# Feed-forward joined to the attention block: batches 0 to 11 woven with the last attention group

### What does this kernel compute?

```python
h = _layernorm(x) * (1 + ca) + sa
x = x + ga * attention(h)            # per head and chunk of 128 tokens:
    G = Kc.T @ Kc + RIDGE_EPS * I;  W = solve(G, Kc.T @ Vc)
    for _ in range(2): U, _ = qr(W @ U)      # the subspace, rank 8
    S_new = 0.9 * S + U @ (U.T @ W);  out = 0.125 * (Qc @ S_new)
h = _layernorm(x) * (1 + cb) + sb
x = x + gb * ffn(h)                  # fp4_linear quantises both operands in blocks of 16
    hid = silu(fp4_linear(h, w_gate)) * fp4_linear(h, w_up)      # 352 wide
    y = fp4_linear(hid, w_down)
```

### Which lines change?

The feed-forward pass is gone as a program of its own; its work is in the attention pass, now `main_pass`, in SBUF that the last group no longer needs. In the last group TensorE weaves the subspace with batches 0 to 4 of the gate and up products and 0 to 3 of the down product, and the output with the rest of batches 4 to 11. Batches 12 to 15 follow by themselves. The prepared input rows stay in SBUF (`hx`), and `s_h` is gone; the last group's attention output is not stored and loaded again. Loads of input rows are issued earlier. The transposed input, the gate and the up results have one buffer each where they had two, and products pass through the ring of eight banks.

```diff
-            if ahead < 0:
-                e.kept_free()
...
+        def last_group(e, g):
+            e.schur_return(g)
+            e.assemble(g)
+            e.kept_free()
+            woven(e, (e.subspace(g), SUBSPACE_UNITS),
+                  (chain(e.turn_rows(), ffn(e, ("g", 0), ("g", 1), ("d", 0), ("g", 2), ("d", 1), ("g", 3), ("d", 2), ("g", 4), ("d", 3))),
+                   3 + 5 * GATE_UNITS + 4 * DOWN_UNITS))
+            e.wk_free()
+            steps = [(kind, b + (kind == "g")) for b in range(GB_N, EARLY) for kind in "gd"]
+            steps.remove(("g", EARLY))
+            woven(e, (e.output(g), OUTPUT_UNITS), (ffn(e, *steps), 7 * GATE_UNITS + 8 * DOWN_UNITS))
+            straight(ffn(e, ("g", EARLY)))
+            for b in range(EARLY, B):
+                if b + 1 < B:
+                    straight(e.gate_up(b + 1))
+                straight(e.down(b))
...
 TensorE
+            def gate_up(self, b):
+                if b % GB_N == 0:
+                    self.pe.wait_ge(hidden.ready, b // GB_N + 1)
+                bank = self.u.fill()
+                for t in range(NC):
+                    last = nc.tensor.transpose(bank[:, t * P:(t + 1) * P], hx[b // GB_N % 2][:, b % GB_N, t], ident[:])
+                self.done(last)
+                m = self.u.mark()
+                yield
...
+                self.u.need(m)
+                for t in range(NC):
+                    for i in range(2):
+                        bank = self.u.fill()
+                        last = nc.tensor.matmul(bank[:, 0:FI], ht[:, t], w_gu[:, i], start=True, stop=True)
+                        self.done(last)
+                    yield
+            def down(self, b):
+                self.pe.wait_ge(hhq_ok, b * 2 + 2)
+                for k, (at, n) in enumerate(FI_CHUNKS):
+                    bank = self.u.fill()
+                    for t in range(NC):
+                        last = nc.tensor.transpose(bank[0:n, t * P:(t + 1) * P], hh[b % 2][:, t, at:at + n], ident[:])
+                    self.done(last)
...
 ScalarE, gate_up
+                if b >= 1:
+                    self.act.wait_ge(hh_ok, b)
...
 SyncE
+                sp.wait_ge(gram_free, 1)
+                sp.wait_ge(saved, 16 * GB_N * (G - 1))
+                for n in range(2):
+                    hidden.load_x(sp, n, s_x1)
+                    hidden.load_md(sp, n, s_mod)
                 tail(G - 2)
                 load_xnt(G - 1)
...
 VectorE
                 schur(G - 1)
-                for n in range(G - 1):
-                    hidden.vector(dve, ch, n, n % 2, passed)
+                for n in range(2):
+                    hidden.vector(dve, ch, n, 2, hx[n], passed)
+                for b in range(GB_N):
+                    quantise(b)
+                    if b:
+                        finish(b - 1)
+                hidden.vector(dve, ch, 2, 4, hx[0], passed)
                 orthogonalise(G - 1)
+                for b in range(GB_N, EARLY):
+                    quantise(b)
+                    finish(b - 1)
+                dve.wait_ge(x1_ok, B + 1)
+                dve.wait_ge(hidden.used, 2)
+                hidden.vector(dve, ch, G - 1, 3, xc[:].rearrange("p (b t) d -> p b t d", t=NC), passed)
+                finish(EARLY - 1)
+                for b in range(EARLY, B):
+                    quantise(b)
+                    if b > EARLY:
+                        finish(b - 1)
+                finish(B - 1)
```

More of the change, by code:

```diff
@@ L21 @@
 from contextlib import ExitStack
+from itertools import chain
 import numpy as np
@@ L126 @@
 class HiddenInput:
-    SETS_LINKS = GB_N * NC + 1
     def __init__(self, nc, sem, x, md, step, small, nhalf):
@@ L148, in __init__ @@
         self.amax, self.scale, self.inv, self.raw, self.mv, self.rstd, self.nm = views
-        self.loaded = [sem(f"hidden_in{i}") for i in range(len(x))]
+        self.loaded = [sem(f"hidden_in{i}") for i in range(2)]
         self.stat_ok, self.rstd_ok, self.pool_chain = sem("hidden_stat"), sem("hidden_rstd"), sem("hidden_pool")
-        self.ready, self.stored = sem("hidden_ready"), sem("hidden_stored")
-    def load(self, sp, n, i, s_x1, s_mod):
+        self.ready, self.used = sem("hidden_ready"), sem("hidden_used")
@@ L155, in load, with load_x @@
+    def load_x(self, sp, n, s_x1):
         at = slice(n * GB_N, (n + 1) * GB_N)
[L156 to L171, removed]
+        sp.dma_start(self.x[n % 2], s_x1[at].rearrange("b p c d -> p b c d")).then_inc(self.loaded[n % 2], 16)
+    def load_md(self, sp, n, s_mod):
+        at = slice(n * GB_N, (n + 1) * GB_N)
+        sp.dma_start(self.md[n % 2], s_mod[at, SB:CB + 1, :].partition_broadcast(P)).then_inc(self.loaded[n % 2], 16)
@@ L172, in vector, with pool @@
+    def pool(self, pool, n):
+        pool.wait_ge(self.stat_ok, GB_N * (n + 1))
+        rsqrt_on_pool(self.nc, pool, self.rstd, self.mv[:, :, :, 1], self.nhalf, self.pool_chain, n).then_inc(self.rstd_ok, 1)
+    def vector(self, dve, ch, n, loads, src, passed):
+        V, x, md = self.nc.vector, self.x[n % 2], self.md[n % 2]
+        dve.wait_ge(self.loaded[n % 2], 16 * loads)
         for b in range(GB_N):
-            token_stats(self.nc, ch, x[:, b], self.raw[:, b], self.mv[:, b], self.stat_ok, passed)
@@ L174, in vector @@
-        dve.wait_ge(self.rstd_ok, k + 1)
+            token_stats(self.nc, ch, src[:, b], self.raw[:, b], self.mv[:, b], self.stat_ok, passed)
+        dve.wait_ge(self.rstd_ok, n + 1)
         ch.link(V.scalar_tensor_tensor(self.nm, self.mv[:, :, :, 0], -1.0, self.rstd, ALU.mult, ALU.mult))
@@ L177, in vector @@
             for t in range(NC):
-                last = V.tensor_scalar(x[:, b, t], x[:, b, t], self.rstd[:, b, t:t + 1], self.nm[:, b, t:t + 1], ALU.mult, ALU.add)
+                last = V.tensor_scalar(x[:, b, t], src[:, b, t], self.rstd[:, b, t:t + 1], self.nm[:, b, t:t + 1], ALU.mult, ALU.add)
         ch.link(last)
@@ L777, in need, with main_pass @@
             self.eng.wait_ge(self.emptied, self.base + mark)
-def attention_pass(nc, Wq, Wk, Wv, Wo, w_gate, w_up, w_down, s_mod, s_c, s_xnt, s_base, s_x1, s_wgu, s_wdn, s_h):
+def main_pass(nc, Wq, Wk, Wv, Wo, w_gate, w_up, w_down, s_mod, s_c, s_xnt, s_base, s_x1, s_wgu, s_wdn, out):
     with ExitStack() as ctx:
@@ L840, in attention_pass, with region @@
         pool_chain, dve_chain, passed = sem("pool_chain"), sem("dve_chain"), sem("passed")
-        free, kept_free = (x.rearrange("p q c -> p (q c)") for x in (gram, kept))
-        n_x, n_md = GB_N * NC * D, GB_N * 2 * D
+        def region(x, *shapes):
+            flat = x.rearrange("p q c -> p (q c)") if len(x.shape) == 3 else x
+            at, views = 0, []
+            for shape in shapes:
+                n = int(np.prod(shape))
+                v = flat[:, at:at + n]
+                at += n
+                if len(shape) == 2:
+                    v = v.rearrange("p (t d) -> p t d", d=shape[1])
+                if len(shape) == 3:
+                    v = v.rearrange("p (b t d) -> p b t d", t=shape[1], d=shape[2])
+                views.append(v)
+            assert at <= flat.shape[1]
+            return views
@@ new lines, in main_pass @@
+        tokens, wide = (NC, D), (NC, FI)
+        hx = region(gram, (GB_N, NC, D), (GB_N, NC, D))
+        hmd = [region(blocks[:, i], (GB_N, 2, D))[0] for i in (0, 2)]
+        w_in, w_in_down, y0, hht_, x2 = region(kept, (2 * NW, D), (FI,), tokens, (NW, NC * P), tokens)
+        hht = hht_.rearrange("p k (t m) -> p k t m", m=P)
+        y1, ht = region(blocks[:, 4], tokens, tokens)
+        x0, x1 = region(blocks[:, 6], tokens, tokens)
+        sg, up, w_gu, gb0, gb1, gb2, ga3 = region(scaled[:], wide, wide, (2, FI), (1, D), (1, D), (1, D), (1, D))
@@ L845, in attention_pass @@
+        hh0, hh1, w_dn, q_amax, q_scale, q_inv, base1 = region(work[:], wide, wide, (NW, D), (NC * NBI,), (NC * NBI,), (NC * NBI,), tokens)
+        base2, base3 = region(wk[:], tokens, tokens)
+        hh, ys, xs, gb = [hh0, hh1], [y0, y1], [x0, x1, x2], [gb0, gb1, gb2]
+        bases = [base_in[:], base1, base2, base3]
+        gas = [ga[:]] + [m[:].rearrange("p (u d) -> p u d", u=1) for m in minus] + [ga3]
         small = [c[:].rearrange("p c d -> p (c d)") for c in cg]
         small_at = lambda at, n: small[at // BANK][:, at % BANK:at % BANK + n]
-        hidden = HiddenInput(
-            nc, sem, [x[:, 0:n_x].rearrange("p (b t d) -> p b t d", t=NC, d=D) for x in (free, kept_free)],
-            [free[:, n_x + i * n_md:n_x + (i + 1) * n_md].rearrange("p (b v d) -> p b v d", v=2, d=D) for i in range(2)],
-            outer_all[:], small_at, nhalf[:])
@@ L851, in attention_pass @@
-        gram_free, kept_read, nhalf_ok = sem("gram_free"), sem("kept_read"), sem("nhalf_ok")
+        hidden = HiddenInput(nc, sem, hx, hmd, outer_all[:], small_at, nhalf[:])
+        gram_free, kept_read, wk_read, nhalf_ok = sem("gram_free"), sem("kept_read"), sem("wk_read"), sem("nhalf_ok")
```

(213 more changed lines are left out.)

202 lines of the change are left out of this document (2 added, 200 removed).

### What did one profiled run look like?

How to read it: one execution, slowest core, us unless ns; L and a number is a source line. 1 busy time by engine, 2 the same in 40 slices (tenths; PEclk the granted TensorE clock), 3 DMA queues, 4 the chain that set the end, 5 groups by cost and what they waited for, 6 DMA issues and landing times. The chain is left out here.

```text
span 1635.9 us, 48649 instructions
## 1 busy us (share of the span) xinstructions
PE 996.0 (61%) x19646; PEld 785.3 (48%) x19646; DVE 1289.8 (79%) x3840; ACT 637.2 (39%) x1355; POOL 225.4 (14%) x152
## 2 busy tenths in 40 slices
PE   2335900693477899677899767744650363477775
PEld 1333600552366667566667656633540351355554
DVE  5884499679996798996798998793689403999997
ACT  3553600362244456344566334522330141143432
POOL 3551001001111003211003211014000012000000
PEclk9975955797698899797999897986795695699998
DMA  2654100001000001200001100001321004122220
GB/s 71 183 172 156 52 0 0 16 21 33 3 3 3 4 16 35 92 4 4 4 21 45 65 4 4 25 13 62 96 92 34 2 15 130 40 63 63 63 63 26
DMA packets 58201, 73.42 MB, mean 45 GB/s; under 512 B 4512, under 2 KB 32880, under 8 KB 57984
## 3 DMA queue, kind: packets, MB, share of 16 engines
q1 hardware_dynamic: 57984, 70.38, 13.7%
HBM read 44.61 MB, written 25.76 MB: 43 GB/s over the span
## 5 line engine op out<-in xcount | busy, mean ns | idle before, releaser
L1596 DVE TENSOR_TENSOR a_outer<-a_blocks 128x512 f32<-128x512 f32 (+19 forms) x608 | 309.3, 542 | 11.7
L1604 DVE TENSOR_TENSOR a_blocks<-a_blocks,a_outer 128x512 f32<-128x512 f32 (+19 forms) x608 | 304.1, 533 | 0.8
L1181 ACT ACTIVATE a_work<-a_bank 128x512 f32<-128x512 f32 x192 | 110.2, 603 | 215.7 <-PE a_bank L945 177.3
L1519 POOL TENSOR_TENSOR a_root<-a_recip,a_half 128x32 f32<-128x32 f32 (+2 forms) x24 | 91.6, 3818 | 699.4 <-DVEq L1619 692.6
L945 PE MATMUL a_bank<-a_ident,a_blocks 128*128 128x128 f32 x256 | 37.3, 315 | 168.7 <-DVE a_blocks L1655 167.0
L892 PE MATMUL a_bank<-a_wk,a_cg 128*128 128x512 f32 x256 | 118.5, 607 | 0.0
L945 PEld LDWEIGHTS a_bank<-a_ident,a_blocks 128*128 128x128 f32 x256 | 36.4, 202 | 169.4 <-DVE a_blocks L1655 127.3
L1181 ACT ACTIVATE a_xb<-a_bank 128x512 f32<-128x512 f32 x112 | 63.4, 596 | 104.9 <-PE a_bank L1080 63.2
L963 PE MATMUL a_bank<-a_solve,a_work 32*32 32x64 f32 x4096 | 57.3, 243 | 70.0 <-issue 56.4
L973 PE MATMUL a_bank<-a_solve,a_minus 128*128 128x256 f32 x256 | 89.7, 511 | 1.2 <-issue 0.2
L963 PEld LDWEIGHTS a_bank<-a_solve,a_work 32*32 32x32 f32 x4096 | 48.1, 112 | 77.0 <-issue 75.7
(11 more groups left out here) (210 smaller groups left out, 2345.2 us busy)
## 6 DMA issues: line engine op xcount, KB each, us to landing
f_x<-in_L_attn_x SPq DMA_DIRECT2D x16, 256.0 KB, 3.1
s_xnt<-f_xt SPq DMA_DIRECT2D x16, 256.0 KB, 2.1
s_c<-f_cm SPq DMA_DIRECT2D x16, 256.0 KB, 2.3
s_base<-f_base SPq DMA_DIRECT2D x16, 256.0 KB, 2.8
a_cg<-s_c SPq DMA_DIRECT2D x16, 256.0 KB, 2.7
a_cc<-s_c SPq DMA_DIRECT2D x16, 256.0 KB, 3.5
a_xnt<-s_xnt SPq DMA_DIRECT2D x16, 256.0 KB, 4.4
a_base_in<-s_base SPq DMA_DIRECT2D x16, 256.0 KB, 2.6
```

The source lines that it names most:

```text
L1181: nc.scalar.activation(out, view, ACT.Copy, scale=scale).then_inc(emptied, 1)
L1519: nc.gpsimd.tensor_tensor(root[:, :, a:b], recip[:, :, a:b], half[:, :, a:b], ALU.pow).then_inc(roots_ok, 1)
L1596: return ch.inc(V.tensor_tensor(product, bcast(column, 2, area.shape[2]), bcast(row, 3, area.shape[3]), ALU.mult))
L1604: return ch.inc(V.tensor_tensor(area, area, product, ALU.add))
```

### How long did it take before?

| | |
|---|---|
| time, median of 3 runs | 1638.16 us (1635.64 to 1641.49) |
| time of the profiled execution | 1637.69 us |
| its span | 1635.9 us |
| mean granted TensorE clock | 0.833 |
| VectorE busy | 1289.8 us (79%) |
| TensorE busy | 996.0 us (61%) |
| ScalarE busy | 637.2 us (39%) |
| VectorE idle before the feed-forward pass prepares group 3 | 83.9 us |

### What happened to the run time?

Faster: a run takes 3.5% less time than it did.

The changed kernel takes 1580.14 us (median, 1578.16 to 1582.86) against 1638.56 us of the kernel before, run beside it: a ratio of 0.9645, 95% interval 0.9619 to 0.967. The profiled execution spans 1576.5 us; the one of before spanned 1635.9.

The account below looks back on a forecast made before the run. VectorE was taken to set the time where the change acts, TensorE in the output stretch. Walking VectorE's work from 1122 us through 1188, 1252, 1318, 1458 and 1504 gave 1570, trimmed to 1565 us, range 1538 to 1592.

Parts of the forecast that it names:

- Two groups of input rows take 33 us each: VectorE, free at 1122 us, prepares two groups of input rows at 33 us each, reaching 1188.
- Batches 0 to 3 with 10 us of lateness: Feed-forward batches beside TensorE's subspace work: 54 us, with TensorE late by an estimated 10, reaching 1252.
- Group 2 and the orthogonalisation: On VectorE, preparing group 2 takes 33 us and the orthogonalisation about 33, reaching 1318.
- Output with eight batches: Last group's output with eight batches: TensorE 125 us against VectorE's 108, estimated 140 for blocking, reaching 1458; last rows 5 later.
- The preparation of the last rows: VectorE prepares the last rows in 33 us; the first gate and up products, overlapping nothing, add 8, reaching 1504.
- Three batches and the end: Three batches at 13.6 us and 25 from the last one's start to the span's end, reaching 1570.
- estimates of lateness a little less: Final adjustment of the whole sum: slightly smaller lateness estimates turn 1570 into the stated 1565 us.
- The way to the other side: Stream waits idle TensorE, its clock falls to 0.50, the output's 125 us become 250, time about 1680; chance of slower 0.03.

### Why was the prediction right, and where a step missed?

The forecast was 1565 us, faster, between 1538 and 1592; measured were 1580.14 us against 1638.56. The direction and the mechanism held. **The main cause of the measured gain is that feed-forward work of VectorE now runs while TensorE solves the last attention group:** with both weaves undone and all else of the change kept, the kernel took 1612.08 us (0.9882 of before, where the full change has 0.9645), and the stretch from the end of the last factorisation to the end (the last part) was 493.5 us where the change has 457.0 and the kernel before 513.7. The weave of the output is worth 24.1 us of that and the weave of the subspace 10.1, each undone alone. The rest, 20.2 us, comes with the other parts of the change, of which none was undone alone. The waits in the traces put 18.1 of it down to input rows that are loaded before VectorE wants them: 32.44 us of waiting for a load went, and 14.3 us behind GpSimd's queue came.

The steps, in the order of VectorE's work:

- "Two groups of input rows take 33 us each", 66 in all, counted from the end of the factorisation. This is the step that failed. It took 80.2 us (1119.5 to 1199.7). The loads were in time, as forecast, but the first preparation needs a power on GpSimd, and GpSimd's list had the combine of group 2 before it: VectorE waited 17.68 us where the later ones are 3.40. With the combine moved forward that wait was 3.4 us and the last part 17.0 us shorter, 14.3 of them in this step. The row of the kernel before from which the 33 us were read showed the preparation only when that queue was empty.
- Batches 0 to 3 with 10 us of lateness, 64 us: 63.3 (1199.7 to 1263.0). Right.
- Group 2 and the orthogonalisation, 66 us: 67.0, to 1330.0. Right.
- Output with eight batches, 140 us, and 5 more until the last rows: 137.3. Right in kind and 8 us too long. TensorE was busy 117.70 of 137.00 us where the sum of the rows was 125. That it is mostly TensorE that sets this stretch was shown from both sides: with 28 of its products made narrower, 11.9 us less of TensorE's busy time, the stretch was 8.4 us shorter, while with a rounding step left out, about 11 us less of VectorE's work, it was 3.6 us shorter.
- The preparation of the last rows, 33 us, and 8 for the products behind it: 42.3 us to 1509.6. Right; the wait for the products was 7.85.
- Three batches and the end, 66 us: 66.9. Right.
- The steps added up to 1570 us; I then took 5 off as "estimates of lateness a little less". The trace gives 1576.5, from a start 2.5 us earlier, and the 5 were taken the wrong way. From the factorisation's end: 448 forecast, 457.0 measured, which is 14.2 more in the first step, 7.7 less in the fourth and 2.5 more in the others together. That the total came so near is in part luck: the two largest errors have opposite signs.

The way to the other side, TensorE's clock falling for want of work, did not come. In the output stretch the granted clock was 0.93, and 1.00 from 1340 to 1440 us (2.4 GHz). It was 0.55, close to 1.2 GHz, in the 55 us ahead of it, in which TensorE was busy 0.67 us, and the first products after that still ran at that level: the granted clock was 0.50 from 1330.0 to 1335.2 us, and the eight instructions of the gate and up products that began at 1333.62 took 5.06 us, where the eight from 1340.25 took 2.63.

What the change left lying is 91.8 us of idle VectorE after the factorisation. The pieces with a name: 14.3 for GpSimd's queue, 15.2 for TensorE in the output stretch, 9.2 for the last group's output, 7.8 for the first products of batch 12, 7.8 for the last down product. Of the rest, 13.6 are four undisturbed waits for the power on GpSimd and 10.3 are shorter waits for gate and up results in the other batches. The trace puts the 9.2 down to the fixed order on TensorE. In its timeline:

```profile
1442.53 1.95 PE L1019 MATMUL a_bank<-a_xb,a_xnt 128*128 128x128 f32 x16
1444.32 2.84 PE L777 MATMUL a_bank<-a_work,a_solve 128*128 128x128 f32 x24
1456.82 2.82 PE L769 MATMUL a_bank<-a_ident,a_work 128*128 128x128 f32 x12 [9.66 <-DVE a_work L472]
1459.43 2.90 PE L1019 MATMUL a_bank<-a_xb,a_xnt 128*128 128x128 f32 x16
```

The last two output batches (L1019) stand behind the transposes of batch 11 (L769), which wait 9.66 us for VectorE. VectorE, done with that batch, then waits 9.2 us for the output. Each waits for the other in turn. In the two kernels in which the whole output stands ahead of batch 5, with both weaves or only the output's undone, this wait of 9.2 us is absent; no run moved only these two output batches, so what that would give is not tested.

### What carries over to other kernels?

When two stages are woven, walk along the engine that is full and price each of its waits anew, with the queues of the small engines too: work that is moved earlier meets whatever stands on GpSimd or SyncE at that time, and a row of the old kernel shows that wait only for the old time. Where two streams share one fixed order, put what the next stage waits for ahead of steps that wait for another engine; the 9.2 us above suggest this, and no run tested it by itself. Weaving pays only until the second engine is nearly full: here VectorE's idle time fell from 153.0 to 91.8 us, and in the output stretch, where TensorE was busy 117.70 of 137.00 us, mostly TensorE set the pace.

### What did the runs show of the hardware?

Work on GpSimd slowed VectorE while both read and wrote SBUF. In the changed kernel the combine of the last group falls on the quantisation of batch 11. VectorE there, against the same rows of batch 12 in the same kernel:

```profile
1444.32 2.70 DVE L465 TENSOR_TENSOR a_work<-a_work 128x704 f32<-128x704 f32 x2
1446.94 3.08 DVE L466 TENSOR_SCALAR a_outer<-a_work 128x704 int32<-128x704 int32 x2
1449.94 2.01 DVE L467 TENSOR_SCALAR a_outer<-a_outer 128x704 f32<-128x704 f32 x2
...
1513.67 1.62 DVE L465 TENSOR_TENSOR a_work<-a_work 128x704 f32<-128x704 f32 x2
1515.21 0.95 DVE L466 TENSOR_SCALAR a_outer<-a_work 128x704 int32<-128x704 int32 x2
1516.08 0.95 DVE L467 TENSOR_SCALAR a_outer<-a_outer 128x704 f32<-128x704 f32 x2
```

The three pairs take 7.79 us beside GpSimd's four products and sums (1444.4 to 1451.1 us) and 3.52 alone, so 4.3 us were lost. That is nearly the whole rise of 4.4 us in VectorE's busy time; with both weaves undone, where the combine of the last group is over before VectorE quantises a batch, the busy time was 360.60 us, as in the kernel before (360.73). GpSimd's operations took 1.42 to 1.85 us there and 1.26 where VectorE waited. With the combine of group 2 moved beside the factorisation, 8.0 us were lost to 11.7 us of GpSimd, and two multiplications of VectorE from whose side it was taken fell from 2.20 and 1.74 us to 1.22 and 0.68. The Trainium skill, page "SBUF — State Buffer", section "SBUF: two separate sides", says that VectorE and GpSimd share one pair of ports, and that one instruction holds it to its end, on VectorE's side by operations in a two-port mode or with two SBUF inputs. Both traces agree so far that VectorE lost time beside GpSimd's 128x512 products and sums, 4.3 and 8.0 us; that one of them holds the ports to its end these rows do not show. A row of the kernel with both weaves undone fits it: a sum of GpSimd that began at 1405.01 us, 0.07 after a product of VectorE of 1.63 us, took 2.69 us, where the seven operations ahead of it took 1.26 or 1.27 each.

Not every operation of GpSimd did this. In the changed kernel a `pow` of 128x32 ran on GpSimd from 1081.12 for 5.66 us; VectorE's pairs of 480 elements inside that time, and its pair of 448 after it:

```profile
1082.33 1.26 DVE L1553 TENSOR_TENSOR a_outer<-a_blocks 128x480 f32<-128x480 f32 x2
...
1085.25 1.23 DVE L1553 TENSOR_TENSOR a_outer<-a_blocks 128x480 f32<-128x480 f32 x2
...
1088.09 1.16 DVE L1553 TENSOR_TENSOR a_outer<-a_blocks 128x448 f32<-128x448 f32 x2
```

With 480 elements the pair took 1.23 to 1.26 us, in proportion to the undisturbed 1.16 us of 448; in the kernel with the combine moved, a pair of 480 beside that combine took 2.29. So this `pow`, which has two SBUF inputs of its own, did not hold VectorE for its length. Where this differs from the port rule above, the measurement decides.
